# The value products of key blocks 1, 2 and 3 of a head group issued in one run

## The diff under test

The values of a group are issued in two runs, and not three: key block 0 alone (four heads), then blocks 1, 3 and 2 (twelve products). The second run of group 0 stands where that of block 2 stood, so blocks 1 and 3 move back behind pieces 12 and 13 of the scores and the output projection. In groups 1 and 2 it stands where blocks 1 and 3 stood, so block 2 moves forward, and with it ScalarE's copy of the bank, which in group 1 is now ahead of "normalise". In group 3 both runs stand side by side behind the last piece. The counts of `pv_done` follow.

```diff
-        ("late_maxima", 11), ("z_rows", 2), ("split", 0), ("scores", 10), ("turn", 1), ("scores", 11), ("values", 1), ("z_rows", 3),
+        ("late_maxima", 11), ("z_rows", 2), ("split", 0), ("scores", 10), ("turn", 1), ("scores", 11),  ("z_rows", 3),
         ("late_maxima", 12), ("scores", 12), ("turn", 2), ("late_maxima", 13), ("projection", 0), ("late_maxima", 14), ("scores", 13),
-        ("late_maxima", 15), ("projection", 1), ("projection", 2), ("projection", 3), ("values", 2), ("layernorm", 0), ("layernorm", 1),
+        ("late_maxima", 15), ("projection", 1), ("projection", 2), ("projection", 3), ("values", 1), ("layernorm", 0), ("layernorm", 1),
...
-        ("scores", 19), ("maxima", 1), ("maxima", 2), ("first_weights", 0), ("values", 3), ("scores", 20), ("maxima", 3), ("scores", 21),
-        ("values", 4), ("normalise", 0), ("maxima", 4), ("normalise", 1), ("normalise", 2), ("maxima", 5), ("scores", 22),
+        ("scores", 19), ("maxima", 1), ("maxima", 2), ("first_weights", 0), ("values", 2), ("scores", 20), ("maxima", 3), ("scores", 21),
+        ("values", 3), ("normalise", 0), ("maxima", 4), ("normalise", 1), ("normalise", 2), ("maxima", 5), ("scores", 22),
         ("scores", 23), ("first_weights", 1), ("maxima", 6), ("maxima", 7), ("normalise", 3), ("x1_rows", 0), ("scores", 24),
-        ("x1_rows", 1), ("values", 5), ("maxima", 8), ("maxima", 9), ("scores", 25), ("maxima", 10), ("scores", 26), ("x1_rows", 2),
+        ("x1_rows", 1),  ("maxima", 8), ("maxima", 9), ("scores", 25), ("maxima", 10), ("scores", 26), ("x1_rows", 2),
...
-        ("first_rows", 0), ("scores", 38), ("values", 9), ("scores", 39), ("values", 10), ("values", 11),
+        ("first_rows", 0), ("scores", 38), ("scores", 39), ("values", 6), ("values", 7),
...
                 def values(n):
-                    b, g, cls = i - 1, n // 3, n % 3
-                    pe.wait_ge(exp_done, n_of(40 * b + 10 * g + (4, 8, 10)[cls]))
+                    b, g, rest = i - 1, n // 2, n % 2
+                    pe.wait_ge(exp_done, n_of(40 * b + 10 * g + (10 if rest else 4)))
...
-                    for s, at in (((0, 0),), ((1, 0), (3, 3 * P)), ((2, 0),))[cls]:
+                    for s in ((1, 3, 2) if rest else (0,)):
                         for hl in range(4):
-                            slot, col = (hl, 0) if cls == 0 else (4 + hl, at) if cls == 1 else (8 + hl // 2, 2 * P * (hl % 2))
+                            slot, col = ((hl, 0), (4 + hl, 0), (8 + hl // 2, 2 * P * (hl % 2)), (4 + hl, 3 * P))[s]
```

More of the change, by code:

```diff
@@ L73, in stages_of_a_step @@
         ("late_maxima_rows", 0), ("queries", 2), ("layernorm", 3), ("maxima", 0), ("queries", 3), ("load_w2", 0), ("scores", 18),
-        ("scores", 19), ("maxima", 1), ("maxima", 2), ("first_weights", 0), ("values", 3), ("scores", 20), ("maxima", 3), ("scores", 21),
-        ("values", 4), ("normalise", 0), ("maxima", 4), ("normalise", 1), ("normalise", 2), ("maxima", 5), ("scores", 22),
+        ("scores", 19), ("maxima", 1), ("maxima", 2), ("first_weights", 0), ("values", 2), ("scores", 20), ("maxima", 3), ("scores", 21),
+        ("values", 3), ("normalise", 0), ("maxima", 4), ("normalise", 1), ("normalise", 2), ("maxima", 5), ("scores", 22),
         ("scores", 23), ("first_weights", 1), ("maxima", 6), ("maxima", 7), ("normalise", 3), ("x1_rows", 0), ("scores", 24),
-        ("x1_rows", 1), ("values", 5), ("maxima", 8), ("maxima", 9), ("scores", 25), ("maxima", 10), ("scores", 26), ("x1_rows", 2),
+        ("x1_rows", 1),  ("maxima", 8), ("maxima", 9), ("scores", 25), ("maxima", 10), ("scores", 26), ("x1_rows", 2),
         ("x1_rows", 3), ("first_weights", 2), ("scores", 27), ("maxima", 11), ("maxima", 12), ("maxima", 13), ("scores", 28),
-        ("gates", 0), ("logits", 0), ("values", 6), ("scores", 29), ("scores", 30), ("maxima", 14), ("memory", 0), ("memory", 1),
-        ("first_weights", 3), ("maxima", 15), ("scores", 31), ("maxima", 16), ("tables", 0), ("scores", 32), ("values", 7),
-        ("maxima", 17), ("rank", 0), ("first_expert", 0), ("maxima", 18), ("scores", 33), ("memory", 2), ("maxima", 19), ("values", 8),
+        ("gates", 0), ("logits", 0), ("values", 4), ("scores", 29), ("scores", 30), ("maxima", 14), ("memory", 0), ("memory", 1),
+        ("first_weights", 3), ("maxima", 15), ("scores", 31), ("maxima", 16), ("tables", 0), ("scores", 32), ("values", 5),
+        ("maxima", 17), ("rank", 0), ("first_expert", 0), ("maxima", 18), ("scores", 33), ("memory", 2), ("maxima", 19),
         ("scores", 34), ("scores", 35), ("memory", 3), ("memory", 4), ("scores", 36), ("scores", 37), ("maxima_rows", 0), ("memory", 5),
-        ("first_rows", 0), ("scores", 38), ("values", 9), ("scores", 39), ("values", 10), ("values", 11),
+        ("first_rows", 0), ("scores", 38), ("scores", 39), ("values", 6), ("values", 7),
     ]
@@ L1086, in values_in @@
                     if n == 0 and later(i, 2):
-                        act.wait_ge(pv_done, n_of(12 * b))
+                        act.wait_ge(pv_done, n_of(8 * b))
                     act.activation(v_aug[:, n, :, 0:DH], ms_ps[0][:, 0:D].rearrange("p (h d) -> p h d", d=DH), ACT.Copy,
@@ L1140, in exps @@
                     b, g, q = i - 1, piece // 10, piece % 10
-                    cls = min(q // 4, 2)
-                    n = 3 * g + cls
+                    first = q < 4
                     act.wait_ge(st_ready, n_of(40 * b + piece + 1))
-                    if q % 4 == 0 and (n >= 3 or later(i, 2)):
-                        act.wait_ge(pv_done, n_of(12 * b + n - 2))
+                    if q in (0, 4) and (g or later(i, 2)):
+                        act.wait_ge(pv_done, n_of(8 * b + 2 * g - 1 if first else 8 * b + 2 * g))
                     act.activation(probs[:, q, :], st_ps[piece % 2][:, :], ACT.Exp, scale=SCORE_SCALE).then_inc(exp_done, 1)
                 def o_out(n):
-                    b, g = i - 1, n // 3
-                    if n % 3 < 2:
+                    b, g = i - 1, n // 2
+                    if n % 2 < 1:
                         return
-                    act.wait_ge(pv_done, n_of(12 * b + n + 1))
+                    act.wait_ge(pv_done, n_of(8 * b + n + 1))
                     if g == 0 and later(i, 2):
@@ L1378, in values @@
                             pe.wait_ge(c_read, 1)
-                    if cls == 0 and (g >= 1 or later(i, 2)):
+                    if not rest and (g >= 1 or later(i, 2)):
                         pe.wait_ge(o_evac, n_of(4 * b + g))
                     out = pv_ps
-                    for s, at in (((0, 0),), ((1, 0), (3, 3 * P)), ((2, 0),))[cls]:
+                    for s in ((1, 3, 2) if rest else (0,)):
                         for hl in range(4):
-                            slot, col = (hl, 0) if cls == 0 else (4 + hl, at) if cls == 1 else (8 + hl // 2, 2 * P * (hl % 2))
+                            slot, col = ((hl, 0), (4 + hl, 0), (8 + hl // 2, 2 * P * (hl % 2)), (4 + hl, 3 * P))[s]
                             width = T - s * P
                             last = pe.matmul(out[32 * hl:32 * hl + 32, s * P:T], v_aug[:, s, 4 * g + hl, :], probs[:, slot, col:col + width],
-                                             start=cls == 0, stop=cls == 2, skip_group_check=True)
+                                             start=s == 0, stop=s == 2, skip_group_check=True)
                     last.then_inc(pv_done, 1)
```

## What the kernel has to compute

```python
# attention, with a second, gated memory path beside it
scores = einsum('bhtd,bhsd->bhts', q, k) * scale
scores = where(causal, -inf, scores)
seq_out = einsum('bhts,bhsd->bhtd', softmax(scores), v)
attn = (seq_out + gated * mem_val) @ out_w.T + out_b
x = layernorm(x + attn)
# mixture of 4 experts, top 2 of them for each token
logits = x @ wr + br
x = layernorm(x + gated sum of the two experts' layers)
```

## The kernel as it stood

| | before |
|---|---|
| median of 3 runs | 1018.24 us |
| span of the profiled execution | 1016.7 us |
| TensorE busy | 918.7 us (90%) |
| VectorE busy | 733.4 us (72%) |
| ScalarE busy | 594.7 us (58%) |
| value matmuls (L1386) x1024 | from 73.7 to 578.3 us |
| TensorE busy, 320 to 380 us | 58.77 of 60 us |
| VectorE busy, 320 to 380 us | 52.69 of 60 us |
| ScalarE busy, 320 to 380 us | 34.08 of 60 us |

### Its profile

One profiled execution on the slowest core, in us unless ns is written; L12 is line 12 of the kernel. 1 busy time (PEld: TensorE's weight loads), 2 busy tenths in 40 slices (PEclk: granted clock), 3 DMA queues, 4 the chain that ended last, 5 costly groups with the idle time before them and its releaser, 6 DMA issues. The chain is left out here.

```text
span 1016.7 us, 26592 instructions
## 1 busy us (share of the span) xinstructions
PE 918.7 (90%) x7976; PEld 671.6 (66%) x7977; DVE 733.4 (72%) x2689; ACT 594.7 (58%) x1357; POOL 430.7 (42%) x413
## 2 busy tenths in 40 slices
PE   3788999998999999999997988999999999999960
PEld 1244666656656666576664777888889978898850
DVE  5628789887898898889986678765654775555564
ACT  4147455564564555645556667676686756666663
POOL 7417144474273544734437624332223253232333
PEclk9779999999999999999999989999999999999985
DMA  4876203304124133040030632232233233233265
GB/s 151 254 205 153 57 23 95 96 26 139 52 68 122 43 95 96 23 146 22 27 142 21 243 135 41 44 53 44 44 52 71 39 85 54 46 51 50 44 187 181
DMA packets 60086, 89.48 MB, mean 88 GB/s; under 512 B 8636, under 2 KB 49488, under 8 KB 58928
## 3 DMA queue, kind: packets, MB, share of 16 engines
q1 hardware_dynamic: 44952, 61.80, 20.8%
q0 software_dynamic: 13728, 21.90, 11.4%
q10 hardware_dynamic: 1280, 4.19, 1.2%
HBM read 52.26 MB, written 35.47 MB: 86 GB/s over the span
## 5 line engine op out<-in xcount | busy, mean ns | idle before, releaser
L2008 DVE CUSTOM_DVE_ANT_0 junk<-sm,mask_ts 128x512 bf16<-128x512 f32 (+3 forms) x512 | 219.7, 486 | 60.4 <-PE sm L1406 58.8
L1146 ACT ACTIVATE arena_b<-st 128x512 f32<-128x512 f32 x320 | 180.3, 598 | 107.1 <-PE st L1368 106.0
L988 POOL DMA_INDIRECT sums<-arena_b x64 | 112.5, 1758 | 255.1 <-DVE arena_b L2242 245.0
L2204 DVE TENSOR_TENSOR arena_b<-arena_b 128x256 f16<-128x256 f32 (+1 forms) x280 | 116.6, 430 | 98.8 <-ACT arena_b L1222 96.5
L1366 PE MATMUL st<-arena_a 128*128 128x384 f16 (+3 forms) x512 | 126.4, 304 | 11.7 <-DMA arena_a<-max_row 7.6
L1406 PE MATMUL sm<-arena_a 128*128 128x512 f16 (+3 forms) x512 | 112.9, 309 | 12.6 <-DVE maxes L2008 5.0
L1557 PE MATMUL st<-arena_b,arena_a 128*128 128x256 f16 (+1 forms) x840 | 113.9, 273 | 6.4 <-DVE arena_b L1888 4.9
L1570 PE MATMUL pv<-arena_a,arena_b 128*128 x816 | 113.3, 276 | 0.0
L1557 PE MATMUL sm<-arena_b,arena_a 128*128 128x256 f16 (+1 forms) x840 | 110.5, 268 | 0.0
L1570 PE MATMUL sm<-arena_a,arena_b 128*128 x792 | 109.9, 275 | 0.0
L1218 ACT ACTIVATE arena_b<-sm,arena_b 128x256 f32<-128x256 f32 (+1 forms) x140 | 65.5, 468 | 66.1 <-PE sm L1557 50.0
(11 more groups left out here) (364 smaller groups left out, 1733.7 us busy)
## 6 DMA issues: line engine op xcount, KB each, us to landing
arena_b<-slots SPq DMA_DIRECT2D x32, 260.0 KB, 2.8
arena_a<-w SPq DMA_DIRECT2D x8, 1024.0 KB, 5.8
arena_b<-x_tr SPq DMA_DIRECT2D x8, 512.0 KB, 4.2
q_rows<-arena_b SPq DMA_DIRECT2D x32, 128.0 KB
k_rows<-arena_b SPq DMA_DIRECT2D x32, 128.0 KB
arena_a<-q_rows SPq DMA_DIRECT2D x32, 128.0 KB
arena_a<-k_rows SPq DMA_DIRECT2D x32, 128.0 KB
res<-x_tok POOLq DMA_DIRECT2D x8, 512.0 KB, 4.5
```

The lines of the kernel that those rows point to most:

```text
L988: pool.indirect_dma_start(sums, bass.IndirectOffsetOnAxis(ap=token_now[:, 1 - par, m:m + 1], axis=0), y_out[1 - par][:, m, :], None, compu ...
L1146: act.activation(probs[:, q, :], st_ps[piece % 2][:, :], ACT.Exp, scale=SCORE_SCALE).then_inc(exp_done, 1)
L2008: last = dve.tensor_tensor_reduce(junk[:, n % 3, at:at + width], sm_ps[n % 3][:, at:at + width], mask_ts[:, T - width:T], 1.0, NEG, ALU.ad ...
L2204: dve.tensor_tensor(g_lo[par][:, hc, 0:rows], g_32[:, hc % 4, 0:rows], g_hi[par][:, hc, 0:rows], ALU.subtract).then_inc(hid_done, 1)
```

## Forecast, written ahead of the run

TensorE, busy 58.77 of 60 us, was taken to set the pace. Terms of 2.5 - 0.5 + 5 - 2 - 0.7 made about +4 us, so 1022 us, with a range of 1013 to 1029.

## Measured

The edit cost 0.73% of the run time.

The changed kernel takes 1026.29 us (median of 20 runs, 1019.40 to 1030.28) against 1018.17 us of the kernel before (20 runs, 1013.75 to 1023.57): a ratio of 1.0073, with a 95% interval of 1.0058 to 1.0088. By the ratio it is slower by some 7.4 us (the two medians differ by 8.1 us). The sign and the range of the prediction hold; the size was forecast at about half of it.

What follows compares the result with a forecast made beforehand.

Steps and rivals of the forecast that it cites:

- The sign and the range of the prediction: Whole kernel: slower, chance 0.54, with a range of 1013 to 1029 us.
- The edge of a run: Four value runs a batch removed: 0.25 us each with the gap ahead, 8 us over 32 runs.
- Without the run behind piece 11: Group 0: TensorE waits some 0.95 us ahead of piece 12; with later products +0.8 us in each of six steps.
- The wait for the maxima ahead of their transposes: Group 0: this wait gives back about half; +2.5 us net in six steps, -0.5 us in the other two.
- Group 1's copy: Group 1: normalisations begin 1.6 us later, delaying piece 22's exponential; +0.7 us net over seven steps, 5 us.
- Group 2 keeps its gain: Group 2: the gain of the merged value run stays, -2 us.
- group 3 -0.7 us: Group 3: only -0.7 us, as the next step's first piece often waits for the maxima's DMA anyway.
- the 8 us of edges: All groups: 32 runs' edges removed make 8 us; if waits find slack, most stays, about 1012 us; faster had chance 0.24.

## Review

### Why the prediction was right in its sign and short in its size

A step is one batch, and its four groups have four heads each. A score piece is one bank of a group's scores, numbered through the groups from 0 to 39. An edge is what TensorE spends where a run of value products begins and ends. By a middle step I mean one of steps 2 to 6 of the eight.

The main cause of the slowdown is the copy of the bank in group 1. The products of its block 2 were moved ahead of the layer norm's last pass on ScalarE, and ScalarE's copy of the finished bank moved with them. ScalarE works its queue in order, so the three normalisations and the exponential behind them stood behind a copy that waited for the end of a longer run of TensorE. With that copy alone put back, and all of TensorE's runs as in the changed kernel, the kernel took 1018.77 us, a ratio of 1.0010 (0.9982 to 1.0038) to the kernel before in place of 1.0073 (1.0058 to 1.0088): by the two ratios 6.4 us of the 7.4 us. With that one group alone changed in the kernel before it took 1025.51 us, a ratio of 1.0060 (1.0036 to 1.0084). TensorE's clock is not the cause: the mean granted clock was 0.959 over 20 executions of the changed kernel, and 0.959 too over 12 of a kernel with both of the new waits for ScalarE removed and all seven runs kept, which took 1018.06 us.

The prediction was 1022 us, +4 us; measured were +7.4 us, and +9.3 us in the attention of the profiled executions. Its steps, one by one, each measured as the change in the distance between the first value products of one group and the next, summed over the eight steps of the two traces:

- *The edge of a run costs TensorE 0.21 us, 0.25 with the gap ahead of it.* This holds. Behind group 2, where nothing else changed, a middle step is 0.10 us longer with a score piece of 0.34 us moved in, so 0.24 us shorter without it. The stretches of groups 2 and 3 below are given without that piece. The Trainium skill ("TensorEngine Tiling (Array Packing)", section "Tiling Modes", "Key Properties") says that a change of the tiling mode drains the engine. By that rule a 128x32 run between 128x128 work has such an edge, and the trace agrees.
- *Without the run behind piece 11, TensorE waits 0.95 us for ScalarE, late by its cast.* This holds: the trace of the changed kernel has 0.92 us in five steps. When ScalarE's cast was moved and no matmul, the wait went.
- *The wait for the maxima ahead of their transposes gives half of it back, +2.5 us net, and -0.5 us in the two steps without the cast.* The total came close, +1.6 us against +2.0, but by luck. In the middle steps that wait stayed at 0.2 to 0.3 us, and over all steps it went from 4.7 to 4.3 us only, where the prediction took off more than 2 us. VectorE's maxima there come from matmuls that stand behind the longer run too, so VectorE was delayed as much as TensorE. Three middle steps lost 0.75 us each and one 0.69 us, the first step lost nothing, and the last two gained 0.8 us each, where 0.25 us each was forecast.
- *Group 1's copy delays the exponential that piece 24 waits for, +5 us over seven steps.* The mechanism and the sum hold, +5.7 us. The shares were off: the wait is 0.74 us, but a middle step lost 0.35 us only, as the edge and a wait of 0.23 us for VectorE went at the same place. The last two steps made up for it with 0.9 and 2.4 us, the latter partly with TensorE's clock at half.
- *Group 2 keeps its gain, -2 us, and group 3 -0.7 us.* These are the terms that failed, by 4.4 us: measured are +0.3 and +1.4 us. The first six steps do keep 0.23 us each in group 2. In the seventh, a wait of TensorE for VectorE's memory products grew from 1.18 to 1.79 us and took it all; in the eighth, the granted clock fell to 0.57 for 4 us. What group 3 saved went into the wait for the DMA that brings the maxima to the next step. That DMA is issued before group 3's products start (389.50 against 389.72 us in the step shown), so shorter products bring it no sooner. At the ends of the steps the wait for it grew from 1.5 to 4.0 us, and in all from 4.6 to 7.5 us.

What the forecast lacked as a whole is that the 8 us of edges are not kept as a sum. With the wait in group 0 and the one in group 1 both removed and all seven runs kept, the kernel took 1018.06 us, a ratio of 0.9989 (0.9969 to 1.0008): no gain that can be told from none. TensorE is busy 58.77 of 60 us before the change, yet VectorE is busy 52.69, and where TensorE came earlier it often met VectorE's maxima or the maxima's DMA. Removing the 0.92 us in group 0 brought 0.5 us a middle step; the wait ahead of the transposes grew from 0.29 to 0.70 us. In the trace of that kernel the five middle steps did keep some 2.5 us, from the first products of group 0 to those of group 3, of the 3.8 us of edges there (15 at 0.25 us). The first step lost 2.4 us there, for the most part to ScalarE's copy behind a DMA (3.79 us, against 2.23 us before), and the last two lost 1.9 us together, with a wait of 0.95 us for VectorE in each that was 0.2 us before.

How much of the last step's part belongs to the change stays open, as each kernel has one trace and the half clock shows at different places in them.

### What to carry to other kernels

When work is merged or moved on one engine, look at what the other engines do in the same named stage: here the products were free to move, and the copy that moved with them was not, as it stood ahead of work that had its data already. Look also at what a run covered where it stood: a microsecond of matmuls behind a score piece hid a microsecond of another engine's cast (1.00 us of products, a wait of 0.92 us without them). And a saving on an engine that is 98% busy is worth its length only up to the next engine that is nearly as busy; take the second wait in each stretch as the bound.

### What the runs showed of the hardware

Windows of the kernel after, in the last step (busy us of PE, PEld, DVE, ACT and POOL with counts, then granted clock as a share of full, DMA share, GB/s):

```profile
552.00:556.00 4.00, 2.04 (x18) 0.91 (x18) 3.83 (x11) 2.36 (x5) 0.99 (x2) 1.00 0.03 8
556.00:560.00 4.00, 2.72 (x20) 1.03 (x24) 0.94 (x1) 1.13 (x2) 4.00 (x3) 0.58 0.00 0
560.00:568.00 8.00, 4.75 (x49) 2.79 (x42) 1.72 (x1) 7.19 (x16) 7.50 (x6) 0.99 0.24 70
568.00:570.00 2.00, 2.00 (x20) 1.91 (x24) 1.19 (x2) 1.75 (x3) 0.00 (x0) 1.00 0.92 318
570.00:574.00 4.00, 4.00 (x23) 2.46 (x16) 2.16 (x19) 2.00 (x4) 0.00 (x0) 0.57 1.00 331
```

Windows of the kernel before, the same part of the step:

```profile
549.00:553.00 4.00, 1.86 (x21) 0.80 (x22) 2.13 (x4) 1.64 (x4) 3.77 (x3) 1.00 0.02 5
553.00:559.00 6.00, 3.78 (x36) 2.12 (x34) 1.93 (x1) 6.00 (x14) 5.84 (x5) 1.00 0.24 77
559.00:565.00 6.00, 5.96 (x53) 4.57 (x50) 4.17 (x18) 2.74 (x8) 3.93 (x3) 1.00 1.01 328
```

After stretches in which TensorE was busy 2.04 of 4 and 4.75 of 8 us, the clock fell twice from 2.4 to 1.2 GHz for most of 4 us. The means of 0.58 and 0.57 leave out 0.42 and 0.43 of 4 us of full clock, so by my estimate each fall costs at most 1.7 us. The clock was at 1.00 throughout in the kernel before, where TensorE was busy 5.64 of 10 us from 549 to 559 us, a share much like the 9.51 of 16 us after. In this trace the second fall comes when the waits are over and TensorE is busy without a gap: a value run at 569.77 took 1.37 us to the next matmul, where others took 1.00 us.

A copy put forward does not bring the end of a transfer forward: in the first step ScalarE idled 2.23 us for a DMA that still read the target of its copy in the kernel before, and 5.41 us with the copy put forward, and the copy began at 84.35 and 85.05 us.

A small operation of VectorE (128x4, float32) took 0.15 us in the changed kernel, and 0.95 to 0.99 us in five steps of the kernel with the cast later, where it overlapped an operation of GpSimd of 1.47 us; each time the two ended within 0.02 us of each other. In the program that operation of VectorE waits for nothing that GpSimd makes; why it lasts so long is not shown.

The time from ScalarE's copy of the maxima to the first score piece that waited for their DMA ranged from 3.2 to 4.4 us between one step and the next of the middle, so a wait for it is not a fixed length.
